# A three-block transformer chain on 8 cores: the last head group's outputs in two halves, and the values' bias as an identity product

**Trace summary.** The page is one execution under the profiler, slowest core; times in us unless marked ns, Lnnn a source line. Parts: engine busy times, 40 slices in busy tenths (PEclk is TensorE's granted clock), DMA queues, the critical chain, the costliest instruction groups (busy, mean ns, idle before and its releaser), DMA issues.

```text
span 113.7 us, 2040 instructions; the slowest of 8 cores (112.5 to 113.7 us)
## 1 busy us (share of the span) xinstructions
PE 100.5 (88%) x720; PEld 56.3 (50%) x727; DVE 73.0 (64%) x239; ACT 57.6 (51%) x110; POOL 30.1 (27%) x73
## 2 busy tenths in 40 slices
PE   5999897979967999889999999899988999999920
PEld 2376535458952673345546245343333445646910
DVE  0534597597989219999699468821222992699580
ACT  3411442766883059700089359559690324558271
POOL 3097003700000710000006224326272007492000
PEclk9999999999998599999999999999999999999995
DMA  2989999999000007746602505200000000000003
GB/s 59 174 264 352 296 330 352 355 340 348 27 0 6 3 3 226 143 101 167 146 9 68 141 1 147 66 0 4 0 0 6 0 0 0 0 0 0 6 0 92
DMA packets 4801, 12.03 MB, mean 106 GB/s; under 512 B 781, under 2 KB 3190, under 8 KB 4535
## 3 DMA queue, kind: packets, MB, share of 16 engines
q1 hardware_dynamic: 4485, 11.76, 35.0%
q10 hardware_dynamic: 306, 0.14, 0.4%
HBM read 10.55 MB, written 1.31 MB: 104 GB/s over the span
## 4 chain that ended last, share of the span: by engine, by line
PE 67%; DVE 17%; ACT 9%; issue 3%; POOL 1%; ACTq 0%; DVEq 0%
PE banks L552 62%; DVE mx L1180 5%; DVE st L950 2%; PE banks L664 2%; ACT probs L499 2%; PE banks L834 1%; DVE prod L1002 1%; PE banks L574 1%; ACT wdnT L434 1%; DVE x L993 1%; DVE mv L956 1%; ACT logs L396 1%; ACT x L546 1%; ACT probs L437 1%; ACT rstd L397 1%
## 5 line engine op out<-in xcount | busy, mean ns | idle before, releaser
L552 PE MATMUL banks<-idle 128*128 128x512 bf16 x88 | 25.6, 407 | 2.2 <-DVE idle L1070 1.2
L1180 DVE TENSOR_REDUCE mx<-banks 128x1 f32<-128x512 f32 (+3 forms) x44 | 25.2, 634 | 3.5 <-PE banks L552 3.2
L499 ACT ACTIVATE probs<-banks 128x1024 f32<-128x1024 f32 x20 | 19.9, 1022 | 13.9 <-PE banks L552 13.7
L365 POOL TENSOR_SCALAR_AFFINE_SELECT probs<-probs 128x256 f32<-128x256 f32 (+1 forms) x28 | 11.7, 439 | 34.0 <-ACT probs L499 33.4
L552 PE MATMUL banks<-k_in_group,q_in_place 128*128 128x384 bf16 (+3 forms) x62 | 15.7, 300 | 1.4 <-DVE mx L1180 1.1
L552 PEld LDWEIGHTS banks<-idle 128*128 128x128 bf16 x91 | 8.7, 103 | 12.2 <-issue 3.1
L552 PE MATMUL banks<-Q,K 73*128 73x384 bf16 (+2 forms) x64 | 13.7, 301 | 0.0
L552 PE MATMUL banks<-probs,V 128*32 128x512 f32 (+3 forms) x128 | 10.9, 441 | 0.7 <-POOL probs L365 0.6
L552 PE MATMUL banks<-causal,ident 128*128 128x128 bf16 (+1 forms) x50 | 10.8, 225 | 0.1
L552 PE MATMUL banks<-xT,p 128*128 128x256 f32 (+2 forms) x24 | 10.0, 546 | 0.1
L323 POOL TENSOR_SCALAR x<-x,shift_of 128x128 f32<-128x128 f32 x12 | 7.3, 624 | 10.1 <-DVE xn L1039 10.1
(11 more groups left out here) (144 smaller groups left out, 150.8 us busy)
## 6 DMA issues: line engine op xcount, KB each, us to landing
TW1T<-in_TW1T SPq DMA_DIRECT2D x1, 2048.0 KB, 18.0
TW2T<-in_TW2T SPq DMA_DIRECT2D x1, 2048.0 KB, 22.6
p<-in_p SPq DMA_DIRECT2D x2, 704.0 KB, 9.9
Q<-q_parts SPq DMA_DIRECT2D x12, 96.0 KB
K<-k_parts SPq DMA_DIRECT2D x12, 96.0 KB
p<-in_p SPq DMA_DIRECT2D x1, 828.0 KB, 11.7
k_parts<-qkp SPq DMA_DIRECT2D x2, 256.0 KB, 3.5
p<-in_p SPq DMA_DIRECT2D x1, 448.0 KB, 6.8
```

What stands on the lines that cost most here:

```text
L365: last = nc.gpsimd.affine_select(out=diagonals, in_=diagonals, pattern=[[0, diagonals.shape[1]], [1, P]], base=0, channel_multiplier=-1, c ...
L499: nc.scalar.activation(probs[:, g % 2, 2 * j:2 * j + 2, :], ps[:, bank:bank + 2, :], ACT.Exp, scale=SCALE)\
L552: return nc.tensor.matmul(o, lhsT, rhs, start=start, stop=stop, **kw)
L1180: nc.vector.tensor_reduce(out=mx[:, first:first + heads, t], in_=scores, op=ALU.max, axis=AX_X)\
```

**Timings so far.**

| | us |
|---|---|
| time, median of 2 runs | 118.31 |
| the 2 runs | 115.88, 120.74 |
| the profiled execution's own time | 115.48 |
| its span on the slowest core | 113.7 |
| span over the 8 cores | 112.5 to 113.7 |
| TensorE busy | 100.5 (88%) |
| VectorE busy | 73.0 (64%) |
| ScalarE busy | 57.6 (51%) |
| GpSimd busy | 30.1 (27%) |

**Reference program.**

```python
x = x + layernorm(L0_attn(layernorm(x)))
x = x + layernorm(L0_ffn(layernorm(x)))
# third block: 16 heads of 8 features, causal
h = layernorm(x)
q, k, v = (einsum('bse,hde->bshd', h, W) + b for W, b in ((Wq, bq), (Wk, bk), (Wv, bv)))
attn = softmax((einsum('bqhd,bkhd->bhqk', q, k) + mask) / sqrt(8))
x = x + layernorm(einsum('bhqk,bkhd->bqhd', attn, v).reshape(b, s, 128))
# fourth block: the gates are a mean over all tokens, so it starts only when all of x is normalized
g = (relu(layernorm(x) @ gate_w1.T + gate_b1) @ gate_w2.T + gate_b2).mean(axis=1)
x = x + layernorm(gelu(layernorm(x) @ mixed_W1(g).T + ...) @ mixed_W2(g).T + ...)
```

**Patch.** It has two parts.

- The values' bias was a product with one row (ones times the bias, 512 columns). It is now four products of an identity matrix with the bias copied to all 128 partitions, which travels in the pack `p6`. One product of zeros follows it instead of three, and the products of zeros around the norm after the attention go from 6, 3, 3, 5, 4 to 4, 3, 1, 2, 3.
- For the last head group, the queries of tokens 0 to 255 are weighed into bank 6 and those of 256 to 511 into bank 4. The early half is copied (VectorE), transposed into bank 7, divided and measured while the late half is still weighed; the late half is copied by ScalarE and transposed into bank 0. GpSimd signals each diagonal square of this group by itself, and the order of VectorE's small steps is changed to fit.

```diff
@@ -54,11 +54,13 @@
 WEIGH_AFTER = ((11, 0), (11, 1), (13, 3), (13, 2))
 LATE_WEIGH_AFTER = ((9, 0), (11, 1), (12, 3), (13, 2))
 OUTPUTS_AFTER = 18
+LATE_QUERIES_IN = 4
+LAST_TURNED_IN = (7, 0)
 POOL_EXPERTS = 3
 
 
 WARM_SPECTRUM = (5, 5, 2, 4, 3)
-WARM_NORMS = ((6, 3, 3, 3, 4), (3, 2), (6, 3, 3, 5, 4))
+WARM_NORMS = ((6, 3, 3, 3, 4), (1, 2), (4, 3, 1, 2, 3))
 WARM_TURN = ((1, 2), (0, 2), (2, 2))
 WARM_STACKS = (1, 5)
 LEAD = 11
@@ -71,7 +73,7 @@
     "p3": dict(gateT=E, ebias=E, needed=E * E, swuT=HID),
     "p4": dict(wupT=E * HID),
     "p5": dict(wdnT=NC * D),
-    "p6": dict(wqT=D, wkT=D, wvT=D, bq=1, bk=1, in_group=G, in_place=HG),
+    "p6": dict(wqT=D, wkT=D, wvT=D, bv=D, bq=1, bk=1, in_group=G, in_place=HG),
     "p7": dict(gw1T=D, gb1=1, gw2_rows=P, gw2_ends=P, gw2T=E + 1, gb2_all=E + 2, pick=2 * QR, Tb1=FC * (E + 1), Tb2=D,
                W1T=F, W2T=FC * D),
 }
@@ -134,7 +136,7 @@
                 at += n
         bqkv = sb("bqkv", [1, 3 * D])
         swdT = sb("swdT", [SH, 2, D])
-        brow = sb("brow", [1, T * D + P])
+        brow = sb("brow", [1, P])
         TW1T, TW2T = sb("TW1T", [P, E, F]), sb("TW2T", [P, E, FC * D])
         wupT, wdnT = sb("wupT", [P, E * HID], BF16), sb("wdnT", [P, NC, D], BF16)
 
@@ -142,7 +144,6 @@
         ones, zeros = sb("ones", [P, P]), sb("zeros", [P, P])
         ident, ident16 = sb("ident", [P, P]), sb("ident16", [P, P], BF16)
         negative, minus_ident16 = sb("negative", [P, P]), sb("minus_ident16", [P, P], BF16)
-        row_ones = w["inv"][0:1, :]
         causal = sb("causal", [P, 4 * P], BF16)
         ones16 = sb("ones16", [H, S], BF16)
         idle = sb("idle", [P, S], BF16)
@@ -221,7 +222,7 @@
         a_spread = [sem(f"a_spread{g}") for g in range(G)]
         a_shifted = [sem(f"a_shifted{g}") for g in range(G)]
         a_mx, a_md, a_st, a_sh, a_sc, a_ex, a_sel = sems("a_mx a_md a_st a_sh a_sc a_ex a_sel")
-        a_av, a_ot, a_otr, a_on = sems("a_av a_ot a_otr a_on")
+        a_av, a_ot, a_otr, a_on, a_ot_end = sems("a_av a_ot a_otr a_on a_ot_end")
         f_xn, f_tr, f_xT, f_h, f_sum, f_g, f_gates, f_picked = sems("f_xn f_tr f_xT f_h f_sum f_g f_gates f_picked")
         f_s1, f_w2, f_mb, f_all, f_scaled, f_pool_w2 = sems("f_s1 f_w2 f_mb f_all f_scaled f_pool_w2")
         f_w1 = [sem(f"f_w1_{n}") for n in range(2)]
@@ -366,10 +367,24 @@
                                                    base=0, channel_multiplier=-1, compare_op=ALU.is_ge, fill=0.0)
                 last.then_inc(a_sel, 1)
 
+            def drop_later_keys_last(diagonals, part):
+
+                pool.wait_ge(a_ex, NEXP // 2 * (G - 1) + part + 2)
+                nc.gpsimd.affine_select(out=diagonals, in_=diagonals, pattern=[[0, diagonals.shape[1]], [1, P]], base=0,
+                                        channel_multiplier=-1, compare_op=ALU.is_ge, fill=0.0).then_inc(a_sel, 1)
+
             settle(a_xn)
-            for g in range(G):
+            for g in range(G - 1):
                 for part in range(4):
                     drop_later_keys(g, part)
+            last_probs = probs[:, (G - 1) % 2]
+            drop_later_keys_last(last_probs[:, 0:HG, 0:P], 0)
+            for part in (1, 2):
+                pair = slice(HG + 2 * (part - 1), HG + 2 * part)
+                drop_later_keys_last(last_probs[:, pair, 0:P], part)
+                drop_later_keys_last(last_probs[:, pair, 3 * P:4 * P], part)
+            for at in (0, 2 * P):
+                drop_later_keys_last(last_probs[:, 2 * HG:NEXP, at:at + P], 3)
             settle(f_xn)
             pool.wait_ge(tw_loaded, 32)
             pool.wait_ge(f_gates, 1)
@@ -510,6 +525,8 @@
                     if j == 2 and g == 1:
                         act.wait_ge(a_av, 1)
                         nc.scalar.activation(oT[:, 0, :], ps[:, 6, :], ACT.Copy).then_inc(a_ot, 1)
+            act.wait_ge(a_av, G + 1)
+            nc.scalar.activation(oT[:, (G - 1) % 2, S // 2:S], ps[:, LATE_QUERIES_IN, S // 2:S], ACT.Copy).then_inc(a_ot_end, 1)
 
             for half in HALVES:
                 rsqrt(1, half)
@@ -703,8 +720,9 @@
 
 
             def values_bias():
-                pe.wait_ge(brow_loaded, 16)
-                mm(ps[:, 2, :], row_ones[0:1, 0:P], brow[0:1, 0:T * D], stop=False, skip_group_check=True)
+                pe.wait_ge(loaded["p6"], 16)
+                for t in range(T):
+                    mm(ps[:, 2, t * D:(t + 1) * D], ident[:], w["bv"], start=t == 0, stop=False, skip_group_check=True)
                 keep_warm(WARM_NORMS[1][0])
 
             def project(half):
@@ -718,7 +736,6 @@
 
             def first_projection():
                 values_bias()
-                pe.wait_ge(loaded["p6"], 16)
                 project(0)
                 keep_warm(WARM_NORMS[1][1])
 
@@ -823,14 +840,42 @@
                 if key_tile == 2:
                     last.then_inc(a_av, 1)
 
+            def weigh_last(key_tile):
+
+                g = G - 1
+                pe.wait_ge(a_sel, 4 * g + (1, 4, 7, 5)[key_tile])
+                if key_tile == 0:
+                    pe.wait_ge(a_ot, g)
+                    pe.wait_ge(a_ex, NEXP // 2 * g + 3)
+                first = key_tile * P
+                for bank, a, b in ((6, first, S // 2), (LATE_QUERIES_IN, max(first, S // 2), S)):
+                    if a >= b:
+                        continue
+                    for h in range(HG):
+                        j, at = ((h, 0), (HG + h, 0), (2 * HG + h // 2, 2 * P * (h % 2)), (HG + h, 3 * P))[key_tile]
+                        last = mm(ps[VW * h:VW * (h + 1), bank, a:b], V[:, key_tile, HG * g + h, :],
+                                  probs[:, g % 2, j, at + a - first:at + b - first], start=key_tile == 0,
+                                  stop=key_tile == (1 if bank == 6 else 2))
+                    if (bank, key_tile) in ((6, 1), (LATE_QUERIES_IN, 2)):
+                        last.then_inc(a_av, 1)
+
+            def turn_last_outputs(half):
+                if half:
+                    pe.wait_ge(a_ot_end, 1)
+                else:
+                    pe.wait_ge(a_ot, G)
+                    pe.wait_ge(a_on, G - 1)
+                for t in (2 * half, 2 * half + 1):
+                    last = nc.tensor.transpose(ps[:, LAST_TURNED_IN[half], t * P:(t + 1) * P], oT[:, (G - 1) % 2, t * P:(t + 1) * P],
+                                               ident[:])
+                last.then_inc(a_otr, 1)
+
             def turn_outputs(g):
                 pe.wait_ge(a_ot, g + 1)
                 pe.wait_ge(a_sh, min(g + 3, G))
                 if g:
                     pe.wait_ge(a_on, g)
                 for t in range(T):
-                    if g == G - 1 and t == T // 2:
-                        pe.wait_ge(a_ot, G + 1)
                     last = nc.tensor.transpose(ps[:, 7, t * P:(t + 1) * P], oT[:, g % 2, t * P:(t + 1) * P], ident[:])
                 last.then_inc(a_otr, 1)
 
@@ -852,10 +897,9 @@
                 next_maxima(1)
                 keep_warm(WARM_STACKS[0], 3)
             keep_warm(WARM_STACKS[1], 3)
-            for n in range(G * NEXP + 10):
-                if n < G * NEXP:
-                    exp_scores(*divmod(n, NEXP))
-                    next_maxima(1)
+            for n in range(G * NEXP):
+                exp_scores(*divmod(n, NEXP))
+                next_maxima(1)
                 if n == NMAX * (G - 1) - LEAD + 1:
                     shift_turn(G - 1)
                 for lag, key_tile in WEIGH_AFTER:
@@ -864,11 +908,16 @@
                         weigh(g, key_tile)
                 for lag, key_tile in LATE_WEIGH_AFTER:
                     g, j = divmod(n - lag, NEXP)
-                    if j == 0 and 2 <= g < G:
+                    if j == 0 and 2 <= g < G - 1:
                         weigh(g, key_tile)
                 g, j = divmod(n - OUTPUTS_AFTER, NEXP)
                 if j == 0 and g >= 0:
                     turn_outputs(g)
+            for key_tile in (0, 1, 3):
+                weigh_last(key_tile)
+            turn_last_outputs(0)
+            weigh_last(2)
+            turn_last_outputs(1)
 
 
             pe.wait_ge(loaded["p7"], 16)
@@ -877,7 +926,7 @@
 
             first_weight(0)
             pe.wait_ge(brow_loaded, 16)
-            mm(ps[:, 5, 0:1], brow[0:1, T * D:], dc[0:1, 0:1], stop=False, skip_group_check=True)
+            mm(ps[:, 5, 0:1], brow[0:1, :], dc[0:1, 0:1], stop=False, skip_group_check=True)
             warm_through_norms(2, 1)
 
             def gate_hidden(half):
@@ -1162,12 +1211,13 @@
             for v in range(1, HG):
                 queries_in_place(v)
 
-            def divide(g):
-                dve.wait_ge(a_otr, g + 1)
-                heads = ps[:, 7, :].rearrange("p (t h v) -> p t h v", t=T, h=HG)
-                step.link(nc.vector.reciprocal(orec[:], heads[:, :, :, HD]))
-                o = ao[:, :, g * HG * HD:(g + 1) * HG * HD].rearrange("p t (h d) -> p t h d", h=HG)
```

(52 more changed lines are left out.)

**After the run.** Change in run time: -2.3%.

The changed kernel takes 113.65 us (median of 11 runs), the kernel before 116.86 us (median of 10 runs). The ratio is 0.9768, with a 95% interval of 0.9729 to 0.9807: about 2.7 us faster. Whether it is faster by more than 2% the interval leaves open. Over the executions that remain the kernel before takes 116.38 us (13), the changed one 113.65 us (10).

What follows compares the result with a forecast made beforehand. The prediction took TensorE as the limit from 35.0 us and VectorE from 86.6 us. Its terms, 0.8 + 0.2 + 0.95 = 1.95 us off 115.88 us, gave about 114.0 us, range 112.6 to 116.0.

Steps and rivals of the forecast that it cites:

- The projection is bound by TensorE, the end of the attention by VectorE: Limits claimed on the path that sets the end: TensorE from 35.0 us, VectorE from 86.6 us to the turn at 93.4.
- Two products of zeros fewer, 0.8 us: At the values' bias: dropping two products of zeros gives back 0.8 us at low clock, about half at full clock.
- Whether full rows keep the clock up is open; I put 0.2 us on it: At the values' bias: a possible gain if the full-row product keeps TensorE's clock up, put at 0.2 us.
- The end of the attention, 0.95 us: VectorE's work done before the late half arrives takes 1.15 us off the path; net gain 0.95 us.
- the 0.2 us given back: End of the attention: VectorE's steps, now in two separate chains, no longer fill each other's latency; about 0.2 us lost.
- Fewer products of zeros let TensorE follow: Norm after the attention: fewer products of zeros let TensorE follow the earlier data; no separate size given.
- What comes behind shifts along: After the end of the attention: the rest is bound by TensorE and only moves earlier; no gain of its own.
- The way to the other side, a fall at the norm with fewer products of zeros: TensorE's clock falls after the attention too, costing about 1.2 us, and the bias fall lengthens: 117.0 us; no separate chance.
- The base: Whole kernel before the change: the lower measured time, 115.88 us, from which the forecast gain was subtracted.

**Why the prediction held, and which term was mis-sized.**

The forecast was 114.0 us, from 1.95 us off a base of 115.88 us. Measured were 113.65 us and a gain of 2.7 us (ratio 0.9768, 0.9729 to 0.9807). The time was met in part by luck: the gain was larger than forecast and the base higher, and the two errors have opposite signs.

In what follows a turn is TensorE's transpose of a normalized half, and the two turns at the bias are those of the third block's input.

**The main cause** of the outcome: the values' bias as a product with one row let TensorE's clock fall to half (1.2 GHz) just behind it, on 44 of 104 cores by their mean clocks, and in each of the 13 executions of the kernel before the slowest core was one of those. With the identity product no core of 80 fell. With the bias part alone the kernel took 114.59 us against 116.38 us before. The end of the attention is the second cause: with it alone the kernel took 115.02 us, and a core at full clock was 1.0 us faster.

- **The projection is bound by TensorE, the end of the attention by VectorE.** The first held only for a core with a fallen clock. At full clock the two turns at the bias were already 3.37 us apart and do not come closer than VectorE's 3.2 us, so all that the bias part can give there is 0.2 us. The second held but for its last 0.31 us, in which the turn before waited for products of zeros.
- **Two products of zeros fewer, 0.8 us.** Half right. At the low clock they are worth 0.7 us: behind a one-row product, turns on fallen cores stood 5.0 us apart with three of them and about 4.3 us with one. But with the identity product and all three products of zeros put back, the turns were 3.19 us apart and one execution took 113.38 us. Whoever keeps the clock up gains this without cutting anything. It was the price of the fall, priced as if it were its own.
- **"Whether full rows keep the clock up is open; I put 0.2 us on it."** This is the term that was mis-sized. With the number of products of zeros held at one, fallen cores needed 4.3 to 4.4 us between the turns and the others 3.18 us: 1.1 to 1.2 us. Together with the zeros the bias part took a fallen core from 5.00 us to 3.20 us, 1.8 us, and in whole runs the bias part alone gave 1.8 us, instead of the 1.0 us forecast for both terms. That these two figures are equal is in part chance. The slowest core does not gain all of 1.8 us, as a core that starts late and keeps its clock is close behind it (113.3 us against 113.7 us in the trace before). What makes up for it are longer falls. With the end of the attention alone changed, one traced core stayed at the low clock up to 42.8 us and lost 3.0 us, two others up to 39.6 us at most and lost 1.7 us. Of the 13 executions before, six have a slowest core with a mean clock of 0.966 or 0.967, which such a longer fall would give (estimate), and a median of 116.87 us; the other seven, at 0.973 to 0.976, have 115.78 us. So the bias part is worth about 1.2 us against these seven and 2.3 us against those six. The profile before showed only the shorter kind. Its fallen core, turning 0.44 us before the core at clock 0.999, still ended 1.2 us behind it: the fall had cost 1.6 us and not the 1.2 us by which the spans differ.
- **The end of the attention, 0.95 us.** Right as a net. On full-clock cores the stretch from the second turn at the bias to the second turn of the next block went from 55.12 us to 54.13 us, 1.0 us. The late half's turn came at the same time (6.04 and 6.09 us after the last exponentials began), and what followed it went from 6.24 us to 5.11 us. VectorE's own part of this is 0.8 us and the products of zeros gave 0.25 us; the smaller terms of the sum (divide, moments, the 0.2 us given back) were not measured one by one.
- **Fewer products of zeros let TensorE follow.** Right, and more than a side remark: with the old ones back, 0.5 us of the 1.0 us was lost, since 21 of them ran until 0.6 us after the data was ready.
- **What comes behind shifts along.** Right. From the turn to the end of the span took 20.3 us in both (93.43 to 113.7 us, 91.78 to 112.1 us).
- **The way to the other side, a fall at the norm with fewer products of zeros.** It did not happen: in the trace after, all eight cores kept the full clock from the third block's start until past 108 us, and no mean clock in the ten executions is under 0.986.
- **The base.** 115.88 us was at the low end; the thirteen executions have a median of 116.38 us. That is why a gain larger by 0.7 us gave a time lower by 0.35 us only.

**Which cores fall** goes with time, and this was not tested by a run. In the trace before, the four cores that fell made the first turn at 34.40 to 34.71 us, the four that did not at 35.09 to 35.88 us. In all four traced kernels with a one-row product the first turn came 28.73 to 29.85 us after the core's clock had first risen (the start of the first full-clock stretch in the trace's record) on each of the 14 cores that fell, and outside of this on each of the 18 others (up to 28.61 us, or from 30.18 us). With the identity product 7 of 32 traced cores lay inside, and none fell. So the identity product did not escape the fall by shifting the time.

Still open: why the time since the clock's first rise tells the cores apart, and why some falls last longer. And a product with 128 rows of ones was not tried, so that rows and contents of the operand are told apart only by the products of zeros, which run through all rows and do not let the clock fall; this is argued, not shown.

**What to carry to other kernels.**

Compare the granted clock core by core before pricing a stage: a dip on some cores can set the time of all. What it costs on a core is read between the same two instructions on a core that kept the clock, and not from the spans, in which late starts are mixed; what it costs the kernel depends on which core is then the slowest. A bias as a one-row product, placed where TensorE is the limit, was worth filling to all rows with an identity here; for other thin products this is a thing to try. After shortening VectorE's path, count the products of zeros in front of the next real one: they are work in order and can eat the gain.

**What the runs showed of the hardware that was not expected.**

TensorE lost its clock while its records show it busy. On core 7 before, it was busy 2.35 of 2.40 us between 34.6 and 37.0 us and fell; with the identity product, core 5 was busy 2.40 of 2.40 us and did not. With the one-row product, two cores of one execution were busy 2.03 us each of the same 2.40 us: one was granted 0.87 and then 0.50, the other 1.00 throughout. What was common to all falls was the product with one row; its width (512, or four times 128 columns) did not remove the falls: 9 of 24 and 8 of 16 cores fell. Short waits stood in front of it, 0.87 us for ScalarE and 0.38 us for VectorE on core 7 before; with the identity product they stand there too (0.87 and 0.37 us on core 5), and its clock stays up.

The traces show two levels of the granted clock, full and half, and changes between them in the middle of the kernel. The page "TensorE: Matmul & The Clock Gate" of the Trainium skill says in Part 1 that the hardware sets the clock by how busy TensorE has been of late. The traces here do not contradict this, but the busy time of the records does not tell which core falls: in this kernel a one-row product counts as busy in the records and did not keep the clock up as the full one did.
